# Earlier image attention, edge gathers spread over three stages, and experts on inputs weighed by their gates

**Profile.** How to read it: one execution, slowest core, us unless ns; L and a number is a source line. 1 busy time by engine, 2 the same in 40 slices (tenths; PEclk the granted TensorE clock), 3 DMA queues, 4 the chain that set the end, 5 groups by cost and what they waited for, 6 DMA issues and landing times.

```text
span 659.5 us, 8992 instructions
## 1 busy us (share of the span) xinstructions
PE 432.4 (66%) x3396; PEld 225.7 (34%) x3406; DVE 482.1 (73%) x615; ACT 201.9 (31%) x222; POOL 355.6 (54%) x290
## 2 busy tenths in 40 slices
PE   6655774218767676776776888788277998645660
PEld 2442223203222222222222335566244664532220
DVE  2956995698999999999999325999515534996332
ACT  2562594023333323323322244312020007212110
POOL 6536406969999999999999000477860000240000
PEclk8857796658999999999999989655566998558856
DMA  8350011524555555555552000000010000000000
GB/s 290 40 231 0 10 52 29 128 79 146 159 146 144 157 143 147 158 144 145 159 144 49 1 11 1 1 2 2 1 21 1 0 1 1 1 3 4 7 5 32
DMA packets 29256, 46.10 MB, mean 70 GB/s; under 512 B 17878, under 2 KB 19320, under 8 KB 28184
## 3 DMA queue, kind: packets, MB, share of 16 engines
q1 hardware_dynamic: 26776, 45.10, 24.1%
q0 software_dynamic: 2368, 0.37, 0.5%
q10 hardware_dynamic: 64, 0.00, 0.0%
HBM read 43.55 MB, written 1.11 MB: 68 GB/s over the span
## 4 chain that ended last, share of the span: by engine, by line
POOL 31%; DVE 22%; PE 19%; issue 16%; SPq 4%; ACT 4%; DMA 2%; DVEq 0%; POOLq 0%; ACTq 0%
POOL dBu L878 14%; POOL hit L865 9%; PE ps L1913 3%; SPq L657 3%; PE ps L2220 2%; POOL work L927 2%; PE ps L2123 2%; POOL work L925 2%; POOL work L914 2%; PE ps L2231 2%; POOL hst L627 1%; DVE work L1681 1%; PE ps L2392 1%; PE ps L2382 1%; DMA work<-in_L_attn_edge_index 1%
## 5 line engine op out<-in xcount | busy, mean ns | idle before, releaser
L1109 ACT ACTIVATE ps<-work,a_neg 128x1020 f32<-128x1020 f32 x64 | 71.3, 1115 | 164.7 <-DVE hst L1450 99.1
L2051 PE MATMUL ps<-hC,ident 128*128 128x512 f32 x256 | 120.9, 594 | 0.0
L1450 DVE TENSOR_TENSOR_SCAN hst<-ps,dBu 128x1024 f32<-128x1024 f32 x43 | 98.2, 2285 | 4.1 <-ACT ps L1109 1.3
L2035 PE MATMUL ps<-late,pick_state 96*128 96x512 bf16 x128 | 39.5, 391 | 85.8 <-DVE hC L1468 67.7
L878 POOL TENSOR_TENSOR dBu<-work,dA 128x1024 f32<-128x1024 f32 x32 | 75.6, 2363 | 2.8 <-DVE hst L1450 2.2
L878 POOL TENSOR_TENSOR dBu<-work,b_sb 128x1024 f32<-128x1024 f32 x32 | 75.9, 2374 | 0.6
L865 POOL DMA_INDIRECT hit<-in_L_attn_edge_values,tab_i x64 | 63.5, 992 | 12.8 <-issue 10.0
L2051 PEld LDWEIGHTS ps<-hC,ident 128*128 128x128 f32 x256 | 48.9, 191 | 42.6 <-issue 33.5
L2035 PEld LDWEIGHTS ps<-late,pick_state 96*128 96x128 bf16 x128 | 7.7, 97 | 136.9 <-DVE hC L1468 116.7
L959 POOL TENSOR_TENSOR work<-work 128x1024 f32<-128x1024 f32 x3 | 5.7, 1912 | 85.7 <-DVE work L1690 85.7
L1468 DVE TENSOR_TENSOR hC<-hst,ps 128x1024 f32<-128x1024 f32 x43 | 51.4, 1194 | 0.8 <-PE ps L2035 0.8
(11 more groups left out here) (361 smaller groups left out, 868.8 us busy)
## 6 DMA issues: line engine op xcount, KB each, us to landing
b_sb<-b_rows_all SPq DMA_DIRECT2D x64, 256.0 KB
dA<-b_rows_all SPq DMA_DIRECT2D x64, 256.0 KB
work<-in_L_attn_edge_index SPq DMA_DIRECT2D x6, 1024.0 KB, 6.5
dA<-in_L_attn_edge_index SPq DMA_DIRECT2D x1, 1024.0 KB, 10.3
dBu<-in_L_attn_edge_index SPq DMA_DIRECT2D x1, 1024.0 KB, 12.3
hit<-in_L_attn_edge_values,tab_i POOLq DMA_INDIRECT x64
late<-work SPq DMA_DIRECT2D x12, 64.0 KB, 2.0
X<-in_x SPq DMA_DIRECT2D x1, 512.0 KB, 3.8
```

Of the source, the lines that this page charges most:

```text
L1109: nc.scalar.activation(dst[:, :, 1:], src[:, :, 1:], ACT.Exp, scale=a_neg[:, n:n + 1]).then_inc(dA_sb, 1)
L1450: V.tensor_tensor_scan(h_buf[i % 3], dA_ps[k], dBu[:, k, :], 0.0, ALU.mult, ALU.add).then_inc(scan_done, 1)
L2035: last = T.matmul(bank(2 + h), pick_state[:, n, :, :].rearrange("p v i -> p (v i)"), parts[:, j * NT + h * HALF:j * NT + (h + 1) * HALF], ...
L2051: last = T.matmul(bank(6 + h), ident[:, :], hC[:, i % 2, h * HALF:(h + 1) * HALF], start=False, stop=(n == S - 1))
```

**Old kernel.**

| | before |
| --- | --- |
| time, median of 3 runs | 662.25 us (661.84 to 662.41) |
| profiled execution, its own time | 661.13 us |
| span of that execution | 659.5 us |
| mean granted TensorE clock | 0.812 |
| busy: PE / DVE / ACT / POOL | 432.4 / 482.1 / 201.9 / 355.6 us |
| the chain that ended last: POOL / DVE / PE / issue | 31% / 22% / 19% / 16% of the span |

**Reference program.**

```python
x = x + _L1_conv_ref(_gn(x), ...)
t = t + _L2_attn_ref(_ln_t(t), ...)
t = t + _L2_ffn_ref(_ln_t(t), ...)
t = t + _L3_attn_ref(_ln_t(t), ...)

# L1: 16 states of 64 channels, two copies
dA = jnp.exp(dt_t[..., None] * A)
h = dA * h + (dt_t * u_t)[..., None] * B_t[:, None, :]
return (h, jnp.einsum('bdn,bn->bd', h, C_t))

# L2_ffn
router_probs = jax.nn.softmax(x @ router_w + router_b, axis=-1)
top_p, top_i = jax.lax.top_k(router_probs, K)
top_p = top_p / jnp.sum(top_p, axis=-1, keepdims=True)
expert_out = jnp.einsum('bnd,edc->bnec', x, expert_w) + expert_b
gathered = jnp.take_along_axis(expert_out, top_i[..., None], axis=2)
return jnp.einsum('bnk,bnkc->bnc', top_p, gathered)

# L3_attn: the last edge of each cell of a block on the diagonal
attn_mask = attn_mask.at[b_safe, rl, cl].set(1.0)
edge_feats = edge_feats.at[b_safe, rl, cl].set(ef_flat)
w_bias = edge_feats[..., 3]
```

**Patch.**

- Head: the third and fourth piece of edges become floats later on ScalarE, behind the copies of the transposed attention; GpSimd makes the keys of the third piece ahead of its wait for VectorE; small weights come in fewer DMAs, and the third piece is loaded between them.
- Planes: VectorE does the products `weigh_planes` that GpSimd did. The planes move to other banks (2, 3, 6, 7) and are copied to SBUF after the transposition. VectorE builds the table behind the scan's second product instead of ahead of the scan.
- Scan: GpSimd does the `dBu` two steps ahead, 43 of the 64 gathers at listed steps, and the later parts of dt (before done ahead of the scan) in quarters at other steps. Of the other gathers 10 are issued behind the scan, each after the one before it has landed, and 11 in the units of the banded attention.
- Experts: the router's bias is added on VectorE instead of by 8 products on TensorE. The gates are split into three bf16 parts, spread over channels by TensorE for one expert at a time, multiplied into the inputs on VectorE, and each expert's product is accumulated in PSUM; the sums by the identity are gone. `bias_and_gates` moves from the middle of the experts to behind them.

```diff
-        h_buf = [hst[:, 0, :], hst[:, 1, :], area(22, 1)]
+        h_buf = [hst[:, 1, :], hst[:, 0, :], area(22, 1)]
         hC = sb("hC", [P, 2, NT])
         b_sb = sb("b_sb", [P, 2, NT])
-        b_buf = [b_sb[:, 0, :], b_sb[:, 1, :], dA[:, 0, :], dA[:, 1, :]]
+        EARLY = 2 * C - 11
+        GATHER_STEPS = [4, 5, 7, 8, 10, 11, 13, 14, 15] + \
+            [S * j + n for j in (1, 2) for n in range(14) if n % 3] + list(range(3 * S, J * S))
+        b_buf = [b_sb[:, 0, :], area(4, 1), dA[:, 0, :], dA[:, 1, :]]
...
-                for dst, src in load_w1():
+                for k, (dst, src) in enumerate(load_w1()):
                     sp.dma_start(dst, src).then_inc(dma_w1, 16)
-            load_edges(2)
+                    if k == 10:
+                        load_edges(2)
...
             sp.wait_ge(b_out, 16)
-            sp.wait_ge(planes_ps, 1)
             late_weights = load_w3()
             for i in range(J * S):
                 j, n = i // S, i % S
+                if i == 2:
+                    sp.wait_ge(planes_ps, 1)
...
+            edge_keys(2)
             pool.wait_ge(w1_dve, 1)
...
-            for q in range(SLOTS // CHUNK):
-                pool.wait_ge(rows_sb, max(2, q + 1))
-                if q >= 2:
-                    pool.wait_ge(hot_used, q - 1)
-                weigh_planes(nc.gpsimd, q % 2, q).then_inc(hot_sb, 1)
-
-            for j in range(1, J):
-                r = slice(j * NT, (j + 1) * NT)
-                pool.wait_ge(dt_log, j + 1)
-                nc.gpsimd.tensor_tensor(dt_act[:, r], dt_act[:, r], dtu[:, r], ALU.add).then_inc(dt_later, 1)
-                pool.wait_ge(dt_later, j)
-                link(nc.gpsimd.tensor_tensor(dtu[:, r], dt_act[:, r], u_act[:, r], ALU.mult))
...
-            for i in range(J * S):
+            def state_input(i):
+
                 j, n = i // S, i % S
                 if i == 0:
                     pool.wait_ge(dtu_sb, 1)
+                    pool.wait_ge(hot_used, 2)
                 pool.wait_ge(b_in[i % 4], 32 * (i // 4 + 1))
                 if i >= 2:
                     pool.wait_ge(scan_done, i - 1)
                 nc.gpsimd.tensor_tensor(dBu[:, i % 2, :], dtu[:, j * NT:(j + 1) * NT], b_buf[i % 4],
                                         ALU.mult).then_inc(dbu_done, 1)
-                if i == 1:
+
+            def later_delta(j, quarter):
+
+                r = slice(j * NT + quarter * N, j * NT + (quarter + 1) * N)
+                pool.wait_ge(dt_log, j + 1)
+                nc.gpsimd.tensor_tensor(dt_act[:, r], dt_act[:, r], dtu[:, r], ALU.add).then_inc(dt_later, 1)
+                pool.wait_ge(dt_later, 4 * (j - 1) + quarter + 1)
+                link(nc.gpsimd.tensor_tensor(dtu[:, r], dt_act[:, r], u_act[:, r], ALU.mult))
+
+            state_input(0)
+            state_input(1)
+            for i in range(J * S):
+                if i + 2 < J * S:
+                    state_input(i + 2)
+                j, n = i // S, i % S
+                if i == GATHER_STEPS[0]:
                     pool.wait_ge(tab_dve, 1)
-                if i >= 1:
-                    gather(i - 1)
-            gather(J * S - 1)
+                if i in GATHER_STEPS:
+                    gather(GATHER_STEPS.index(i))
+                if j + 1 < J and n % 3 == 0 and n < 12:
+                    later_delta(j + 1, n // 3)
             assert J * S == 2 * C
-
+            nc.gpsimd.memset(xpad[:, :, 0:C], 0.0).then_inc(filled, 1)
+
+            def spaced_gather(i):
+
+                pool.wait_ge(gathered, 16 * i)
+                gather(i)
+
+            for i in range(len(GATHER_STEPS), EARLY - 5):
+                spaced_gather(i)
             pool.wait_ge(x_new, 2 * 2)
-            nc.gpsimd.memset(xpad[:, :, 0:C], 0.0).then_inc(filled, 1)
-            nc.gpsimd.memset(eb_bd, 0.0)
+            pool.wait_ge(w_rows_sb, 1)
+            pool.wait_ge(filled, FILLED["alone"])
+            for v in range(2):
+                nc.gpsimd.tensor_copy(pick_expert[:, :, 2 * v:2 * v + 2, :],
+                                      pick_state[:, :, v, 0:C].rearrange("p (q e) c -> p e q c", e=E2))
+            link(nc.gpsimd.memset(eb_bd, 0.0))
             nc.gpsimd.memset(e_bd, 0.0).then_inc(filled, 1)
+            for i in range(EARLY - 5, EARLY):
+                spaced_gather(i)
...
+            units_gathers = iter(range(EARLY, 2 * C))
             for u in range(UNITS):
                 window_weights(u)
                 if u >= 1:
                     window_bands(u - 1)
+                for i in islice(units_gathers, 2 if u % 3 == 1 else 1):
+                    gather(i)
...
             for h in range(2):
                 act.wait_ge(shifted0, h + 1)
                 nc.scalar.activation(pixels(att, h), pixels(att, h), ACT.Exp).then_inc(first_sb, 1)
-            edge_floats(2)
             for h in range(2):
                 act.wait_ge(first_ps, FIRST_PS["turned"] + h)
                 nc.scalar.activation(pixels(att_t, h), bank(2 * h, 2), ACT.Copy).then_inc(first_sb, 1)
-            edge_floats(3)
+            edge_floats(2)
...
             inverse_root(rs4[:, :], bn2[:, :, 1], eps5).then_inc(rs4_sb, 1)
+            edge_floats(3)
...
+            def state_decay(i):
+
                 j, n = i // S, i % S
                 if i == 0:
                     act.wait_ge(dA_zero, 1)
+                    act.wait_ge(dt_sb, 1)
...
+            state_decay(0)
+            state_decay(1)
+            act.wait_ge(planes_ps, 1)
+            for k in range(2):
+                last = nc.scalar.activation(planes[:, 2 * k:2 * k + 2, :], plane_pair(k), ACT.Copy)
+            last.then_inc(planes_sb, 1)
+            act.wait_ge(b_out, 16)
+            act.wait_ge(planes_t, 1)
+            for k in range(2):
+                last = nc.scalar.activation(turned[:, 2 * k:2 * k + 2, :], plane_pair(k), ACT.Copy)
+            last.then_inc(turned_sb, 1)
+            for i in range(2, J * S):
+                state_decay(i)
             norm_steps(2, eps5)
...
-            act.wait_ge(gate_ps, 1)
-            nc.scalar.activation(gate_t, bank(0, 2)[0:G * E2, :], ACT.Copy).then_inc(gate_copied, 1)
+            for h in range(2):
+                act.wait_ge(gate_ps, h + 1)
+                nc.scalar.activation(gate_parts[:, half(h)], bank(h)[0:THIRD, :], ACT.Copy,
+                                     scale=-1.0).then_inc(gate_copied, 1)
+            nc.scalar.activation(gate_t, bank(0, 2)[THIRD:P, :], ACT.Copy).then_inc(gate_copied, 1)
...
-            for q in range(2):
-                hot_rows(q, q).then_inc(rows_sb, 1)
-
-            dve.wait_ge(hot_used, 1)
-            hot_rows(0, 2).then_inc(rows_sb, 1)
-            dve.wait_ge(dt_log, 1)
-            V.tensor_tensor(dt_act[:, 0:NT], dt_act[:, 0:NT], dtu[:, 0:NT], ALU.add).then_inc(dt_sb, 1)
-            dve.wait_ge(dt_sb, 1)
-            V.tensor_tensor(dtu[:, 0:NT], dt_act[:, 0:NT], u_act[:, 0:NT], ALU.mult).then_inc(dtu_sb, 1)
-
-            dve.wait_ge(planes_t, 1)
-            V.tensor_copy(over_i[:, :], bank(0)[0:1, HALF - 1:HALF]).then_inc(over_sb, 1)
-            link(planes_to_table(tab[:, :], g_base[:, 0, :], link))
-            table_indices(link).then_inc(tab_dve, 1)
-
-            dve.wait_ge(part_round, PARTS)
-            dve.wait_ge(b_rows_sb, 1)
-            V.memset(dA_ps[0][:, 0:NT:N], 0.0)
-            V.memset(dA_ps[1][:, 0:NT:N], 0.0).then_inc(dA_zero, 1)
-
+            for q in range(SLOTS // CHUNK):
+                if q >= 2:
+                    dve.wait_ge(hot_used, q - 1)
+                if q < 2:
+                    weigh_planes(V, q % 2, q)
+                    hot_rows(q % 2, q).then_inc(rows_sb, 1)
+                else:
+                    hot_rows(q % 2, q)
+                    dve.wait_ge(dt_log, 1)
+                    V.tensor_tensor(dt_act[:, 0:NT], dt_act[:, 0:NT], dtu[:, 0:NT], ALU.add).then_inc(dt_sb, 1)
+                    dve.wait_ge(dt_sb, 1)
+                    V.tensor_tensor(dtu[:, 0:NT], dt_act[:, 0:NT], u_act[:, 0:NT], ALU.mult).then_inc(dtu_sb, 1)
+                    dve.wait_ge(dt_parts, J)
+                    dve.wait_ge(b_rows_sb, 1)
+                    V.memset(dA_ps[0][:, 0:NT:N], 0.0)
+                    V.memset(dA_ps[1][:, 0:NT:N], 0.0).then_inc(dA_zero, 1)
+                    weigh_planes(V, q % 2, q).then_inc(rows_sb, 1)
...
+                if i == 0:
+                    dve.wait_ge(turned_sb, 1)
+                    V.tensor_copy(over_i[:, :], bank(7)[0:1, HALF - 1:HALF]).then_inc(over_sb, 1)
...
+                if i == 1:
+                    link(planes_to_table(tab[:, :], g_base[:, 0, :], link, turned, table_at))
+                    table_indices(link).then_inc(tab_dve, 1)
...
-            link(V.tensor_copy(lg[:, :, :], lps))
+            link(V.tensor_tensor(lg[:, :, :].rearrange("p (t g) e -> p t (g e)", g=G),
+                                 lps.rearrange("p (t g) e -> p t (g e)", g=G),
```

(155 more changed lines are left out.)

46 lines of the change are left out of this document (23 added, 23 removed).

**Estimate beforehand.** The prediction took stages with different limits, four of them changed on the path that sets the end: 8 + 14 + 6 + 8 = 36 us, so 662.25 becomes about 627 us, range 615 to 641.

**After the run.** The edit saved 5.1% of the run time.

The kernel after takes 628.53 us (median of 4 runs, 628.37 to 629.00); the kernel before took 662.33 us beside it on the same chip (4 runs). The ratio is 0.9494 with the interval 0.9466 to 0.9522: faster by 33.8 us, where 35 had been forecast, inside the range of 615 to 641.

The account below looks back on a forecast made before the run.

Parts of the forecast that it names:

- 8 + 14 + 6 + 8 = 36 us: Whole kernel: predicted gains of the head, the start of the scan, the scan and the experts, in that order.
- The head: Edge work on ScalarE: attention copies ahead of the third piece end the attention about 6 us sooner; 8 us taken.
- The start of the scan: ScalarE's 18.24 us wait for the table goes; table returns behind the second product at 7 to 9 us; net 14 us.
- What it named in passing: Start of the scan: the table takes 7 to 9 us of VectorE, since GpSimd runs beside it with less.
- The scan: Scan steps: GpSimd needs some 3.39 us among the first 48, 3.52 as before in the last 16; gain 6 us.
- The experts: Experts: shorter logits wait 3 us, identity sums 16 us, less costs of 4, 4 and 3 us; gain 8 us.
- The 11 us set against it: Experts: estimated costs, 4 us spreading gates, 4 us products formerly beside the top-2 choice, 3 us splitting and copying.
- the term for the logits: Experts: half of the 6.95 us wait for the logits goes with 8 of 16 small products, 3 us.
- The bias work: Behind the experts: the moved bias work hides behind the next norm, with no cost in the sum.
- The rival, 666 us: Behind the scan: ten gathers landing in some 8 us each hold GpSimd about 40 us too long; slower given 0.04.

**Why the total was right, and which of its steps were not.**

**The main cause.** Of the 32.6 us between the two profiled executions (33.8 between the medians), 24.1 were there before the fourth scan of the state: 10.8 in the head and 13.3 between the one-hots' columns and that scan. The experts gave another 13.0. Against that stand 6.1 us lost in the banded attention and 1.2 behind the experts; the sixty scans from the fourth on gave 2.9. The forecast had 8 + 14 + 6 + 8 = 36 us. Its total held by luck, since its misses nearly cancelled: about 8 us too little for the head and the experts, about 11 too much for the start of the scan, the scan, the banded attention and what lies behind the experts.

**The head: the mechanism was right, the size too small.** The forecast said that ScalarE's 9.10 us of idle time behind the third edge piece goes when the attention's copies come first, for 8 us. With the head's order alone put back the kernel took 634.29 us; in its trace the columns of the one-hots ended 8.7 us later, and the last scan started 8.3 us later: the lead arrives in full. The other 2 us fit the merged loads of weights, which no run undid: with them the third piece was taken at 35.38 us rather than 37.96 even in the old order.

**The start of the scan: the size was right (13.3 us against 14), the reason given only in part.** The forecast credited the end of the 18.24 us wait, with the table placed behind the second product. With the table put back ahead of all scans and nothing else changed the kernel took 628.19 us, against 628.53: the place is worth nothing. What it named in passing, that GpSimd runs beside the table with less, was the gain. The same rows took 16.9 us beside GpSimd's parts of dt and its first inputs (14.35 us busy in that window), 8.4 us in the kernel after, 5.9 us with GpSimd idle, and 10.4 us when all quarters of dt were put beside them. The stretch splits plainly when the kernel before is set against the kernel after with its table ahead of the scans: from the columns to the table 27.8 and 25.7 us, the table 17.0 and 6.0, from it to the fourth scan 10.1 and 8.8. So eleven of fourteen microseconds are the table's shortening.

The Trainium skill, "SBUF — State Buffer", section "Who interferes with whom", states that VectorE and GpSimd share a pair of ports that one of them holds for a whole instruction, that copies and tensor_scalar in their fast modes or operations with two SBUF inputs contend for it, and that a tensor_reduce does not. The trace agrees: the table's reduce took 0.59 us beside GpSimd's quarters and 0.58 us with GpSimd idle, a tensor_scalar 0.29 us with GpSimd idle, 1.76 to 2.38 us beside products of 2.34 us and 0.77 us beside ones of 0.72 us; the 128x768 product took 0.96 us beside GpSimd with one input in PSUM, and with both in SBUF 0.96 us alone but 1.43 us beside it.

**The scan: the gain was 2.9 us instead of 6, since the average was taken over the wrong steps.** The forecast spread GpSimd's jobs over the first 48 steps, at 3.39 us a step against 3.52 before, and gave the last 16 steps nothing. From the fourth scan on the four groups of 16 steps gave 0.8, -0.3, 0.8 and 1.6 us. GpSimd's rows in the second group of 16 steps of the kernel after:

```profile
196.67 2.37 POOL L882 TENSOR_TENSOR dBu<-work,b_sb 128x1024 f32<-128x1024 f32 x1
...
200.59 2.35 POOL L882 TENSOR_TENSOR dBu<-work 128x1024 f32<-128x1024 f32 x1
203.09 0.99 POOL L867 DMA_INDIRECT hit<-in_L_attn_edge_values,tab_i  x1
204.11 2.36 POOL L882 TENSOR_TENSOR dBu<-work,dA 128x1024 f32<-128x1024 f32 x1
```

A step with one quarter of dt, two operations of 0.73 us, takes 3.92 us (196.67 to 200.59), one with a gather 3.52 (200.59 to 204.11). VectorE needs 3.31, and 4.44 in the one step of a group that also gates the output. The gathers start at the fifth step and so lie closer behind it: between GpSimd's inputs for the second group stand eleven gathers, four quarters and one free step of 2.31 us. That makes 11 x 3.52 + 4 x 3.92 + 2.31 = 56.7 us, 3.55 a step. The group took 56.74 us, and 56.44 before: here the quarters ate what the fewer gathers gave. The third group, which has two gathers fewer, took 55.62, and 56.45 before.

The last 15 steps took 51.39 us instead of 52.95, although all but the first two of GpSimd's inputs there have a gather behind them. Two of GpSimd's inputs there, and the scans by VectorE that start beside them:

```profile
304.02 2.36 POOL L882 TENSOR_TENSOR dBu<-work,dA 128x1024 f32<-128x1024 f32 x1
304.26 2.29 DVE L1504 TENSOR_TENSOR_SCAN hst<-ps,dBu 128x1024 f32<-128x1024 f32 x1
...
307.55 2.36 POOL L882 TENSOR_TENSOR dBu<-work,b_sb 128x1024 f32<-128x1024 f32 x1
307.57 2.29 DVE L1504 TENSOR_TENSOR_SCAN hst<-ps,dBu 128x1024 f32<-128x1024 f32 x1
```

The inputs start 3.53 us apart, the scans 3.31. GpSimd came to this group with inputs ready ahead, and VectorE lived on that lead until it was used up. Without quarters in the steps the second and third groups took 54.13 us each, which is VectorE's own 15 x 3.31 + 4.44, although nine or more of GpSimd's steps still have a gather. With gathers in all steps from the fifth, quarters too, no lead builds up: the second group took 62.8 us and the kernel 641.13.

**The units: the gathers there had no term in the sum, and cost 5.2 us.** GpSimd's idle time of 2.68 us a unit before looks long enough for them. With the eleven gathers left out the kernel took 622.97 us against 628.53. In the traces the units, from the first weights to the first new X behind them, took 70.35 us then, 75.55 in the kernel after, 70.29 before, and 70.79 with the gathers moved into the scan. One gather a unit did fit, but in units with two the next weights came about 0.5 us late, in the next to last unit GpSimd fell 1.2 us behind, and behind the last one, where each product waits for the one before, two gathers and their issue added 2.5 us. A gather beside VectorE's work also took 1.79 us instead of 0.95 to 0.99. The rest of the 6.1 us lost in the stage lies ahead of the units, 33.56 us instead of 32.73; this stretch took 31.71 to 35.01 us in the other runs, and what moves it was not tested.

**The experts: right in mechanism, 13.0 us against 8.** The identity sums went, and a round takes 2.15 us instead of a tile's 4.11; with the old tiles alone put back the kernel took 633.68 us, 5.2 more, and from the last division of the top-2 choice to the new X 33.1 us against 25.7. The 11 us set against it for spreading, splitting and products no longer hidden came to about 9: 6.9 us were gained of the 16 that the sums took. Too small was the term for the logits, 3 us: the part up to the top-2 choice gave 6.1. The wait for the logits fell from 6.95 to 2.06 us, the same in every kernel without the bias's eight products. The norm ahead of it took 6.87 instead of 8.09 us, but 6.88 to 8.14 in the other runs, so this part is not by the change alone. Of the 4.9 us that the wait lost some 1.5 are the clock, by an estimate from the rows before, where the sixteen products began 0.33 us apart at first and 0.56 us apart at the end. The windows of the logits, before and then after, show a granted clock of 0.75 and 0.99:

```profile
493.00:501.00 8.00, 6.86 (x32) 5.97 (x32) 0.98 (x2) 0.04 (x1) 0.00 (x0) 0.75 0.01 2
...
471.70:473.80 2.10, 1.97 (x16) 1.86 (x16) 0.04 (x1) 0.00 (x0) 0.00 (x0) 0.99 0.00 0
```

**The bias work did not hide wholly.** The forecast put it behind the next norm at no cost. VectorE was on it from 508.75 to 513.77 us, while ScalarE had the first half of the norm's factors ready at 512.44; the norm's output started at 513.79. From the first new X to that output it is 6.54 us, against 5.21 before, so the move cost 1.3 us, and in each kernel with the bias work there it is 6.28 to 6.55.

**The rival, 666 us by spaced gathers that take 8 us each, did not come.** GpSimd's rows behind the scan after:

```profile
340.39 0.95 POOL L867 DMA_INDIRECT hit<-in_L_attn_edge_values,tab_i  x1 [1.91 <-DMA hit<-in_L_attn_edge_values,tab_i]
343.34 0.95 POOL L867 DMA_INDIRECT hit<-in_L_attn_edge_values,tab_i  x1 [2.00 <-DMA hit<-in_L_attn_edge_values,tab_i]
```

They come 2.95 to 4.05 us apart, 0.95 of it the issue, where nothing stands between them; the last starts at 371.51 us, and the first weights of a unit at 387.35, after GpSimd has waited 14.89 us for VectorE: they cost nothing. The Trainium skill, "DMA: Bandwidth & Descriptors", section "Anatomy of one DMA — SWDGE (gpsimd) path", gives such a transfer a fixed cost of about 2.0 us. The trace is near it: the nine waits for a landing behind an issue took 1.91 to 3.10 us, five of them under 2.1.

What stays open: the block scores, at a granted clock of 0.51, cost 0.9 us more than before; why they meet another clock from kernel to kernel was not tested.

**What to carry to other kernels.**

Where two engines meet at every step and buffers reach two steps ahead, count each engine's work over the steps in which it truly lies, not over the whole loop: a few hard steps are paid for by inputs made ahead, a long row of them is not. When a wait stands in front of a serial stretch, ask which of its rows are longer than they would be alone; here moving a stretch was worth nothing, and clearing GpSimd from beside it eleven microseconds. Idle time counted per unit says nothing of the last unit, where there is no next one to hide behind: end the background work before it. And work moved behind a stage hides only until the next stage needs its engine.

**What the runs showed of the hardware.**

- How far a short VectorE operation stretches beside GpSimd depends on the length of GpSimd's operations: 0.29 us became 1.76 to 2.38 us beside products of 2.34 us, and 0.77 us beside ones of 0.72 us. A serial stretch of such operations took 5.9 us with GpSimd idle, 10.4 beside operations of mostly 0.72 us, and 16.9 beside ones of mostly 2.34 us.
- An indirect DMA of one column held GpSimd for 0.95 to 0.99 us when VectorE left it alone, and for 1.79 us beside VectorE's work in the units, with 0.16 to 0.30 us of issue ahead of it.
- The granted clock of a short run of products differed between kernels that differ elsewhere: the first 64 block-score products took 3.64 us at 0.51 in the kernel after and 1.99 us at 0.95 with the head's old order, and from 2.75 to 3.64 us in the other six.
